# A two-layer mixture-of-experts GNN: layer 0's aggregate with the counts as the stationary operand

**Profile.** How to read it: one execution, slowest core, us unless ns; L and a number is a source line. 1 busy time by engine, 2 the same in 40 slices (tenths; PEclk the granted TensorE clock), 3 DMA queues, 4 the chain that set the end, 5 groups by cost and what they waited for, 6 DMA issues and landing times.

```text
span 621.3 us, 9453 instructions
## 1 busy us (share of the span) xinstructions
PE 559.9 (90%) x2891; PEld 276.8 (45%) x2891; DVE 359.8 (58%) x893; ACT 263.5 (42%) x527; POOL 129.5 (21%) x129
## 2 busy tenths in 40 slices
PE   2369879899999899999989997999999999999991
PEld 2244445545544446654434443444444444444440
DVE  7787998999999595937869777123111111011110
ACT  4749897989997033525342421031111111111110
POOL 2010000001000000771020010343443433433311
PEclk9999998979999898999979999999999999999997
DMA  8836543415111595266575485889999999998951
GB/s 256 259 106 238 190 161 102 171 64 187 64 69 52 181 353 169 82 198 191 207 273 177 159 282 180 147 172 175 182 192 172 171 193 174 170 195 166 172 79 18
DMA packets 120253, 104.83 MB, mean 169 GB/s; under 512 B 89760, under 2 KB 89760, under 8 KB 120128
## 3 DMA queue, kind: packets, MB, share of 16 engines
q1 hardware_dynamic: 107120, 64.26, 41.9%
q0 software_dynamic: 13072, 39.75, 23.8%
HBM read 52.42 MB, written 32.45 MB: 137 GB/s over the span
## 4 chain that ended last, share of the span: by engine, by line
PE 66%; DVE 15%; DMA 5%; issue 5%; ACT 3%; DVEq 2%; SPq 1%; POOL 0%; POOLq 0%; ACTq 0%
PE ps_a L1580 18%; PE ring L1572 14%; PE ps_z L1375 7%; PE ring L1533 5%; PE ring L1356 5%; PE ring L1479 5%; PE ps_a L1375 4%; PE ps_a L1533 4%; DVE hotA L1060 3%; DMA W32b<-in_L_gnn_Wr_dram 2%; DVEq L1071 2%; DVE inv_bc L1133 1%; DMA xs<-in_x_dram 1%; DVE C L1074 1%; DMA CT_dram<-cts 1%
## 5 line engine op out<-in xcount | busy, mean ns | idle before, releaser
L1299 DVE SCALAR_TENSOR_TENSOR ahl<-ring,tab,ahl 128x512 f16<-128x512 f32 x23 | 17.3, 751 | 148.4 <-ACT ahl L770 148.4
L679 ACT ACTIVATE zt<-iota,nslo_c 125x128 f16<-125x128 f16 x288 | 90.3, 386 | 9.6 <-PE ring L1356 4.8
L1572 PE MATMUL ring<-h,csel 128*128 (+1 forms) x396 | 89.1, 379 | 0.0
L1375 PE MATMUL ps_z<-Wr,hT 128*128 128x512 f16 (+1 forms) x312 | 76.8, 387 | 5.2 <-DVE Rout L968 5.2
L1060 DVE TENSOR_SCALAR hotA<-iota,col_c 125x160 f16<-125x160 f16 (+3 forms) x320 | 72.9, 293 | 0.5 <-issue 0.5
L770 ACT ACTIVATE ahl<-ring,tab 128x512 f16<-128x512 f32 x23 | 15.8, 687 | 119.6 <-PE ring L1572 115.3
L1580 PE MATMUL ps_a<-W,agT 128*128 x276 | 63.3, 379 | 0.9 <-DMA agT<-ahl 0.9
L1580 PE MATMUL ps_a<-W,hsel 128*128 x276 | 63.2, 379 | 0.0
L580 POOL DMA_INDIRECT out_dram<-tb,tab x23 | 38.1, 1658 | 119.4 <-ACT tb L756 105.0
L1572 PEld LDWEIGHTS ring<-h,csel 128*128 128x128 f16 (+1 forms) x396 | 38.8, 98 | 46.7
L1533 PE MATMUL ring<-W0ab,aT 128*128 128x512 f16 (+1 forms) x264 | 58.1, 379 | 0.0
(11 more groups left out here) (251 smaller groups left out, 688.3 us busy)
## 6 DMA issues: line engine op xcount, KB each, us to landing
W<-in_L_gnn_Wl_dram POOLq DMA_DIRECT2D x10, 1024.0 KB, 6.4
R_dram<-Rout SPq DMA_DIRECT2D x36, 256.0 KB
H_dram<-h SPq DMA_DIRECT2D x36, 256.0 KB
W<-in_L_gnn_Wr_dram POOLq DMA_DIRECT2D x6, 1024.0 KB, 9.2
h<-R_dram SPq DMA_DIRECT2D x4, 1024.0 KB
h<-R_dram SPq DMA_DIRECT2D x3, 1280.0 KB, 11.5
C<-C SPq DMA_DIRECT2D x1, 2925.0 KB, 12.6
CT_dram<-cts SPq DMA_DIRECT2D x9, 320.0 KB, 2.5
```

What stands on the lines that cost most here:

```text
L679: nc.scalar.activation(absB[:, g % 2, c, :], iota16[0:EP, 0:P], ACT.Abs, bias=nslo_c[:, c, g:g + 1]).then_inc(S["absB_ready"], 1)
L1299: V.scalar_tensor_tensor(out=ahl[:, 1, :], in0=ring[i % 2][:], scalar=inv_of[:, i:i + 1], in1=ahl[:, 0, :], op0=ALU.mult, op1=ALU.subtract ...
L1375: mm = T.matmul(ps_r[r % 3][0:ROWS[t], :], hT[:, b, f, t * P:t * P + ROWS[t]], Wr16[:, e % 2, a, f, :], start=(f == 0 and n == 0), stop=(f ...
L1572: mm = T.matmul(total[:], columns[0:ROWS[s], s, :], hrow(s, b), start=False, stop=(s == NT - 1 and b == 1))
```

**Starting point.**

- median of 3 runs: 622.09 us (618.59 to 622.43)
- the profiled execution's own time: 623.08 us
- its span: 621.3 us
- mean granted TensorE clock: 0.971
- TensorE matmuls busy: 559.9 us (90%)
- VectorE busy: 359.8 us (58%)
- ScalarE busy: 263.5 us (42%)
- GpSimd busy: 129.5 us (21%)
- DMA, mean over the span: 169 GB/s

**Reference program.**

```python
h = jnp.maximum(_layernorm(x, axis=-1), 0.0)
gates = jax.nn.softmax(h @ gate_W + gate_b, axis=-1)
top_v, top_i = jax.lax.top_k(gates, 2)
inv_deg = jnp.where(deg > 0, 1.0 / jnp.maximum(deg, 1.0), 0.0)[:, None]

def sage_conv(h, W_l, b_l, W_r):
    aggr = jax.ops.segment_sum(h[src], dst, num_segments=n) * inv_deg
    return aggr @ W_l + b_l + h @ W_r
# per expert e: g = h; two times g = relu(sage_conv(g, Wl[e, l], bl[e, l], Wr[e, l]))
# out = x + sum over the two chosen experts of top_v * g
```

**Patch.** The aggregate is computed node x feature, with C's tiles as the stationary operand and y as the moving one, ten results of 512 columns in place of twelve of 417. ScalarE scales it by the inverse degree as it reads PSUM, VectorE makes the low part, and both parts (`al`) are turned into aT by a DMA transpose in SyncE's queue. C's ten tile rows are turned by DMA transposes too, into a full `cts`, which GpSimd's queue stores to CT_dram. The degrees are computed as columns. The second half of the loads of R, the first load of layer 1's weights and the bounds and splits of those weights stand at other places. Line numbers in the diff are those of the profile before on the left side.

```diff
-        cts = at("cts", 40960, [P, 3, NPAD], F16)
+        cts = at("cts", 39936, [P, NT, NPAD], F16)
+        cts_rest = at("cts_rest", 39936, [P, 3, NPAD], F16)
...
-        aT = at("aT", 147456, [P, 2, FC, N], F16)
+        TURN = [P] * (NT - 1) + [(TAIL + 15) // 16 * 16]
+        aT = [at(f"aT{t}", 147456 + t * 2048 if t + 1 < NT else 196160, [P, 2, FC, TURN[t]], F16) for t in range(NT)]
...
-        inv_bc = at("inv_bc", 200256, [P, N], F32)
+
+        al = [at(f"al{k}", 200256 + k * 2048, [P, 2, D], F16) for k in range(2)]
...
         def bound_row(e):
 
-            return ps_a[1][0:1, WT:WT + P] if e == 0 else ps_z[0][0:1, 0:P]
+            return ps_z[0][0:1, 0:P]
 
         def bound_column(e):
-            return ps_a[1][:, WB:WB + 1] if e == 0 else ps_z[1][:, 0:1] if e < E - 1 else ps_z[0][:, P:P + 1]
+            return ps_z[1][:, 0:1]
...
+        def load_r(engine, i):
+            e, t0, t1 = R_RUNS[i]
+            full = min(t1, NT - 1)
+            engine.dma_start(h1_as_sum(e, t0, full), R_dram[e, t0:full].rearrange("t p d -> p t d")
+                             ).then_inc(r_in[i], 16)
+            if t1 == NT:
+                engine.dma_start(h1_as_sum(e, NT - 1, NT)[0:TAIL].rearrange("p t d -> p (t d)"),
+                                 R_dram[e, NT - 1, 0:TAIL, :]).then_inc(r_in[i], 16)
...
             sp.wait_ge(S["flag_ready"], 1)
             need_slow = sp.value_load(flag_i[:], min_val=0, max_val=1)
-            for k in range(3):
-                sp.wait_ge(r_stored[k], 16 * ((KT - 1 - k) // 3 + 1))
             sp.wait_ge(S["C_ready"], 1)
-            sp.wait_ge(S["logits_ps"], 1)
-            with sp.If(need_slow == 0):
-                for i in range(4):
-                    load_r(i)
-            load_r(5)
-            load_r(6)
-            for j in range(NT):
-                sp.wait_ge(S["ct_evac"], 2 * (j + 1))
-                sp.dma_start(CT_dram[j * P:j * P + ROWS[j], :], cts[0:ROWS[j], j % 3, :]).then_inc(ct_out[j % 3], 16)
+            sp.wait_ge(S["r_full"], KT)
+
+            def turn_count_rows(s):
+                sp.dma_start_transpose(cts[:, :, s * P:(s + 1) * P], C3[:, s, 0:NPAD]).then_inc(ct_in[s], 16)
+
+            def turn_nodes(t):
+
+                sp.wait_ge(S["agg0_hi"], t + 1)
+                sp.wait_ge(S["agg0_lo"], t + 1)
+                sp.dma_start_transpose(aT[t][:].rearrange("p a c n -> p (a c) n"),
+                                       al[t % 2][0:TURN[t]].rearrange("p a d -> p (a d)")).then_inc(aT_in[t % 2], 16)
+
+            for s in range(5):
+                turn_count_rows(s)
+            for t in range(NT):
+                turn_nodes(t)
+                for s in range(5 + 2 * t, min(7 + 2 * t, NT)):
+                    turn_count_rows(s)
...
+            sp.wait_ge(S["ct_out"], 32)
+            for i in range(2, 7):
+                load_r(sp, i)
...
-            for q in range(3):
-                sp.wait_ge(ct_out[q], 16 * ((NT - 1 - q) // 3 + 1))
-            load_r(4)
...
@@ -492,7 +500,13 @@
 
             pool.wait_ge(S["C_ready"], 1)
             pool.wait_ge(S["r_full"], KT)
-            load_b(0)
+            for k in range(3):
+                pool.wait_ge(r_stored[k], 16 * ((KT - 1 - k) // 3 + 1))
+            pool.wait_ge(S["flag_ready"], 1)
+            need_slow = pool.value_load(flag_i[:], min_val=0, max_val=1)
+            with pool.If(need_slow == 0):
+                for i in range(2):
+                    load_r(pool, i)
...
@@ -517,8 +531,12 @@
                     in_offset=bass.IndirectOffsetOnAxis(ap=tab[:, i, 1:2], axis=0),
                     bounds_check=E * N - 1, oob_is_err=False).then_inc(hg_in[i % 2], 16)
 
-            pool.wait_ge(S["flag_ready"], 1)
-            need_slow = pool.value_load(flag_i[:], min_val=0, max_val=1)
+            for s in range(NT):
+                pool.wait_ge(ct_in[s], 16)
+            pool.dma_start(CT_dram[0:(NT - 1) * P].rearrange("(j p) n -> p j n", p=P), cts[:, 0:NT - 1, :]
+                           ).then_inc(S["ct_out"], 16)
+            pool.dma_start(CT_dram[(NT - 1) * P:N, :], cts[0:TAIL, NT - 1, :]).then_inc(S["ct_out"], 16)
+            load_b(0)
...
@@ -532,9 +550,9 @@
             pool.wait_ge(S["wl_lo"], 4)
             load_pair(6)
             pool.wait_ge(S["tab_in"], 16)
-            pool.wait_ge(S["agg0_scaled"], L0)
-            for q in range(3):
-                pool.wait_ge(ct_out[q], 16 * ((NT - 1 - q) // 3 + 1))
+            for k in range(2):
+                pool.wait_ge(aT_in[k], 16 * (NT // 2))
+            pool.wait_ge(S["ct_out"], 32)
             gather_ct(0)
...
@@ -700,40 +718,29 @@
                 for e in range(1, E):
                     wr_high(e)
 
-            def ct_half(h):
-                j, hh = h // 2, h % 2
-                act.wait_ge(S["ct_ps"], h + 1)
-                if hh == 0 and j >= 3:
-                    act.wait_ge(ct_out[j % 3], 16 * (j // 3))
-                act.wait_ge(S["C_ready"], 1)
-                nc.scalar.activation(cts[0:ROWS[j], j % 3, hh * HALF * P:(hh + 1) * HALF * P],
-                                     ps_ct[hh][0:ROWS[j], 0:HALF * P], ACT.Copy).then_inc(S["ct_evac"], 1)
-
-            for i in range(L0):
-                c, k, (n0, w) = i // len(NC), i % len(NC), NC[i % len(NC)]
-                if i == 1:
-                    wl_high(0)
-                if i == 2:
-                    act.wait_ge(S["gates_done"], 1)
-                    nc.scalar.activation(logit[:], logit[:], ACT.Exp).then_inc(S["exp_done"], 1)
-                if i == 7:
-                    wl_high(1)
-                if i >= 2:
-                    ct_half(2 * (i - 2))
-                    ct_half(2 * (i - 2) + 1)
-                act.wait_ge(S["agg0_scaled"], i + 1)
-                nc.scalar.activation(aT[:, 0, c, n0:n0 + w], ring[i % SLOTS][:, 0:w], ACT.Copy
-                                     ).then_inc(S["agg0_hi"], 1)
-            for k in range(3):
-                act.wait_ge(ct_out[k], 16 * ((NT - 1 - k) // 3 + 1))
+            act.wait_ge(S["gates_done"], 1)
+            nc.scalar.activation(logit[:], logit[:], ACT.Exp).then_inc(S["exp_done"], 1)
+            act.wait_ge(S["inv_ready"], 2)
+            for t in range(NT):
+                r = ROWS[t]
+                if t in (1, 4):
+                    wl_high((1, 4).index(t))
+                act.wait_ge(S["ring_full"], t + 1)
+                if t >= 2:
+                    act.wait_ge(aT_in[t % 2], 16 * (t // 2))
+                nc.scalar.activation(al[t % 2][0:r, 0, :], ring[t % SLOTS][0:r, :], ACT.Copy,
+                                     scale=inv_col[0:r, t:t + 1]).then_inc(S["agg0_hi"], 1)
+            for s in range(NT):
+                act.wait_ge(ct_in[s], 16)
...
@@ -744,10 +751,10 @@
                 act.wait_ge(S["l0_sum"], k + 1)
                 nc.scalar.activation(h1[0:ROWS[t], e, t, 0, :], l0_ring[k % L0_SLOTS][0:ROWS[t], :], ACT.Relu
                                      ).then_inc(S["l0_hi"], 1)
-                if k in (0, 16, 26):
-                    w1_high((0, 16, 26).index(k))
-                if k in (5, 10):
-                    wl_high(2 + (5, 10).index(k))
+                if k in (5, 18, 26):
+                    w1_high((5, 18, 26).index(k))
+                if k in (3, 10):
+                    wl_high(2 + (3, 10).index(k))
...
@@ -1127,14 +1134,15 @@
             V.memset(done_mark[:, 0:1], 0.0).then_inc(S["C_ready"], 1)
 
             dve.wait_ge(S["r_evac"], KT)
-            for k, (n0, w) in enumerate(NC):
-                dve.wait_ge(S["deg_ps"], k + 1)
-                link(V.tensor_scalar(inv_bc[:, n0:n0 + w], ps_r[k][:, 0:w], 1.0, None, ALU.max))
-                link(V.reciprocal(inv_bc[:, n0:n0 + w], inv_bc[:, n0:n0 + w]))
-                V.scalar_tensor_tensor(out=inv_bc[:, n0:n0 + w], in0=ps_r[k][:, 0:w], scalar=0.0,
-                                       in1=inv_bc[:, n0:n0 + w], op0=ALU.is_gt, op1=ALU.mult
+
+            def inverse_degrees(rows, tiles, n):
+                deg = ps_z[0][rows, tiles]
+                inv = inv_col[rows, tiles]
+                link(V.tensor_scalar(inv, deg, 1.0, None, ALU.max))
+                link(V.reciprocal(inv, inv))
+                V.scalar_tensor_tensor(out=inv, in0=deg, scalar=0.0, in1=inv, op0=ALU.is_gt, op1=ALU.mult
                                        ).then_inc(S["inv_ready"], 1)
-            dve.wait_ge(S["inv_ready"], len(NC))
+                dve.wait_ge(S["inv_ready"], n)
...
@@ -1215,39 +1223,24 @@
                 link(V.tensor_scalar(slot_k[:, :, NT - 1], slot_k[:, :, NT - 1], beyond[:, 0:1], None, ALU.add))
                 V.tensor_copy(slot_i[:], slot_k[:]).then_inc(S["slots_ready"], 1)
 
-            def agg0_low(i):
-                c, k, (n0, w) = i // len(NC), i % len(NC), NC[i % len(NC)]
-                dve.wait_ge(S["agg0_hi"], i + 1)
-                V.tensor_tensor(aT[:, 1, c, n0:n0 + w], ring[i % SLOTS][:, 0:w], aT[:, 0, c, n0:n0 + w],
```

(220 more changed lines are left out.)

**Outcome.** New time over old: 1.014, so slower.

With the change the kernel takes 628.88 us (median of 4 runs, 626.56 to 631.49), against 620.34 us before (617.88 to 622.43): a ratio of 1.014, 95% interval 1.0074 to 1.0206. It is slower by 1.4%. The profiled execution took 626.56 us; its span is 624.8 us.

What follows compares the result with a forecast made beforehand. TensorE was taken to bound the stretch from the degrees to layer 0. From 622.1 us, 10 us for that stage and 4 us in layer 0's products were subtracted, giving 608 us, range 600 to 619.

Steps and rivals of the forecast that it cites:

- TensorE bounds the stretch: From the degrees to layer 0's products, 62.5 us before the change, TensorE's work was taken to set the time.
- the stage loses about 10 us: Degrees to layer 0: aggregate 2.2 us less, 7.2 us of turns off TensorE, some 52 us left, all gain on the path.
- the new transfers, twenty turns of 4 us, hide behind those 52 us: SyncE's queue before layer 0: overlapped turns stay hidden, since tile 0's products need only tile 0's aggregate.
- The strongest way to the other side: Turns one after another, 80 us; buffers hold the ring, late W1 stops layer 0: 630 us; slower by over 1%: 0.08.
- the ring: Before layer 0, in the 630 us case: the two al buffers hold up the ring, delaying the counts' store and first W1 load.
- the later bounds give the second load of W1 more room: Layer 0's products: bounds three tiles later give the W32b load room; 4 of roughly 6 us counted as gained.
- The degrees, forecast at 4 to 6 us: Start of the changed stretch: degrees become 100 matmuls of one column, estimated from ten four-column matmuls taking 0.39 us.
- the steps behind layer 0 do not change: Everything after layer 0's products was claimed to stay as before, with no gain or loss counted.

**Why the prediction was wrong.**

Forecast were 608 us and a gain; measured were 628.9 us against 620.3, a loss. The main cause: the turn of a node tile lands 25.0 us after its issue, because 3 MB of turned counts are stored by GpSimd's queue at 242.7 us (and 2 MB of layer 1's weights, W1, loaded right behind it, and another 2 MB of weights from 261.1 us on), and through the two `al` buffers, which hold a scaled tile until its turn has landed, this stops TensorE for 11.7 and 2.3 us ahead of and in layer 0. With that store alone held until the node tiles were turned, the longest landing was 9.2 us, TensorE went from the aggregate into layer 0 without a wait, and the kernel took 615.3 us.

- **That TensorE bounds the stretch, and the stage loses about 10 us: right up to its end.** The aggregate took 44.8 us (forecast 43.9, before 46.1), the ten groups of turns left TensorE, and the aggregate ended at 262.0 us, 9.2 us before layer 0 used to begin.
- **That the new transfers, twenty turns of 4 us, hide behind those 52 us: the step that failed.** The way from the first degree matmul to layer 0 was 65.4 us, 11.7 us of it the wait for a buffer. The forecast took the 4.0 us of one turn from a stretch without a 3 MB store or 2 MB load beside it. The median stayed there, 4.5 us; the longest was 25.0 us, and a chain over two buffers is set by the longest. It also overlooked what the change itself puts there: the counts used to be stored in ten pieces as they were ready, 2.5 us each; after it they go as one block of 2.9 MB and one of 0.2 MB, at the time when the last five node tiles are turned. The Trainium skill, DMA: Bandwidth & Descriptors, section "Issuing engines are not separate DMA queues", says that transfers of different issuing engines run on the same 16 DMA engines and interleave. The trace agrees that the engines are shared: GpSimd's store delayed SyncE's turns, with the DMA engines busy all the time from 243 to 262 us. Interleaving did not keep a turn quick: beside the store alone one landed 12.1 us after its issue, 1.0 us behind the store's own landing.
- **The price of the wait was more than the wait.** Behind the first stop of 11.7 us 12 matmuls took 4.62 us, behind the second of 2.3 us 24 took 7.03 us, 3.6 us more than the 2.75 and 5.34 us that as many take in the same layer at the full clock. The mean granted clock was 0.72 between 262 and 282 us (a mix of the levels 1.2 and 2.4 GHz); with the store held it was 1.00 there and 36 matmuls took 7.93 us.
- **The strongest way to the other side, 630 us, had the buffers and the ring right and the cause wrong.** It let the twenty turns run one after another, 4 us each. They did not become slow by themselves: the ten turns of counts had landed at 242.7 us, and with the store held TensorE did not wait for a turn. With nine buffers instead of two and GpSimd's transfers unmoved, the kernel took 619.8 us: three turns still took 25.6 to 29.8 us, but the loss against the kernel before was gone. That the time came so near 630 us is therefore luck in part: the bound of the first W1, which it had stop TensorE, stopped nothing.
- **That the later bounds give the second load of W1 more room, 4 us: the room shrank.** VectorE takes a bound of each expert's W1 in the buffer W32b; later VectorE and ScalarE split it into fp16 parts, which frees W32b for the next load. The second expert's bound went from tile 9 to tile 12, but the split before it from tiles 2 and 3 to tiles 6 and 7. So the load has five tiles, not six. In the kernel of the change TensorE stopped 1.9 us for this bound and 1.1 us for the third, and went on at the full clock; before it stopped 2.7 us and then took 8.31 us for 24 matmuls, 3.0 more than at the full clock. That is 2.7 of the 4 us, but with layer 0 begun late: with the store held, and layer 0 on time, TensorE stopped 4.9 us for the second bound and 1.1 us for the third, and 24 matmuls took 7.03 us, 7.7 us in all against 5.7 before. There the load also landed later after its issue, 14.3 us against 11.5 before and 11.3 in the kernel of the change, beside loads of R that were issued from 282 us on. With the bound two tiles further on the second stop was gone and the kernel took 608.3 us. That this is the forecast time is luck: it was reached with two more edits and not in the forecast's way.
- **The degrees, forecast at 4 to 6 us, took 8.6.** Before, they took 7.3 us (208.80 to 216.05). The matmuls are as cheap as thought, but TensorE stood 1.9 and 2.2 us among them without waiting for an engine or a transfer of the program. Holding the turns of counts back did not remove the stops (1.6 and 1.4 us), and beside a W1 load one was 5.3 us. Each ended 1.3 to 1.5 us after a 16 KB transfer of the queue that the profile calls instruction, in all seven kernels with these degrees: the cheap row most likely ran ahead of its own instructions. No run tested that.
- **That the steps behind layer 0 do not change: a gain missed.** The last bound's spread used to stop TensorE for 3.0 us before the first group of layer 1; it now stands behind that group, and the first group runs without it. From the end of layer 0 the span went on for 236.3 us, against 239.3 us before.

The sum of the profiled executions: the degrees begin 0.5 us earlier, the way to layer 0 is 2.9 us longer (65.4 against 62.5), layer 0 is 4.0 us longer (114.8 against 110.8; its stop of 2.3 and the low clock's 3.6 us, less the 2.7 us gained at the bounds, are 3.2 of them), what follows 3.0 us shorter, together 3.5 us, the difference of the spans. The medians lie 8.5 us apart; the runs of the kernel after spread over 5 us, and the one profiled was its fastest, 2.3 us under the median, while the profile before is of an execution of 623.08 us, 2.7 us above the median it is compared with. So the profiles show the place of the loss and less than half of its size.

**What to carry to other kernels.**

When work moves from TensorE to the DMA engines, do not price its transfers by the median of a quiet stretch: look for the largest block that another queue sends at the same time, and ask how many buffers stand between its delay and the busy engine. Hold such a block back until the small transfers on the path have landed, if its reader is far away; here that one move was worth 13.5 us. When many matmuls are replaced by very short ones, count on stops between them that their own price does not have: here 4.2 us in all among 100 matmuls. When a use is moved later to give a load more room, check that what frees the load's buffer was not moved later by more.

**What the runs showed of the hardware.**

- Small transfers do not share the DMA engines with large ones in a way that keeps them quick. A turn of 256 KB takes 3 to 5 us. Beside one 2 MB load from GpSimd's queue it took 7.9, 9.2 and 12.8 us, beside the 3 MB store alone 12.1 us, beside store and 2 MB load with a further 2 MB load behind them 25.0 and, with nine buffers, 29.8 us. The turns of 7.9 to 12.8 us landed 0.4 to 1.0 us after the large block beside them.
- SyncE's queue can stand too: the issue of one turn, 1.2 us at the least, took 18.5 us in the kernel with nine buffers, and the next turn was issued only at 276.0 us.
- A row of one-column matmuls, 100 of them at about 0.4 us for nine, had stops of 1.4 to 2.2 us that no wait explains, and of 5.3 and 5.5 us while a W1 load was in flight. The second stop ended 1.4 us after the end of a 16 KB transfer of the instruction queue in each of seven kernels.
